# End stage of a fused attention and channel-mix kernel: last four heads' sums in one chain, first tile's mix moved to GpSimd, its squares to ScalarE

## The diff under test

Group 7's sums are made for its four heads at once in place of two pairs, behind tile 0's transposes in place of around them. The oT of groups 6 and 7 go side by side into `ps_bg`, and one reciprocal, one multiplication and one addition of VectorE serve both. The statistics of tile 1 are cut at half the columns in place of three quarters. The receptance's mix of tile 0 moves from two VectorE instructions to four of GpSimd, its squares move from VectorE to ScalarE, and its output is sigmoid times value plus h2, with the sigmoid made by ScalarE and the addition by GpSimd. The key matmuls run with the contraction chunk as the outer loop. Each of the three outputs has a semaphore of its own.

```diff
@@ -156,2 +156,3 @@
         relu, kaT = sb("relu", [P, NC, TQ]), sb("kaT", [P, NC, TQ])
+        sigmoid, weighted = sb("sigmoid", [P, C]), sb("weighted", [P, NC, P])
         tanh, gated, y = sb("tanh", [P, NQ, C]), sb("gated", [P, NQ, C]), sb("y", [P, NQ, C])
@@ -176,2 +177,3 @@
         halo_q_bank = unit_bank[Q1][:, TQ:TQ + NC]
+        oT_bank = (GROUPS - 1) * (ps_bg[:, 0:P],) + (ps_bg[:, P:2 * P],)
         pv_bank = (GROUPS - 3) * (ps_pv[:, 0:P],) + (ps_mx[1][:, 0:P], ps_pv[:, 0:P], st_bank[0][:, 0:P])
@@ -223,3 +225,4 @@
         fr_full, tanh_done = sem("fr_full"), sem("tanh_done")
-        fv_full, gated_ready, y_ready, out_done = sem("fv_full"), sem("gated_ready"), sem("y_ready"), sem("out_done")
+        fv_full, gated_ready, y_ready, out_done = sem("fv_full"), sem("gated_ready"), sems("y_ready", 3), sem("out_done")
+        sigmoid_ready, weighted_ready = sem("sigmoid_ready"), sem("weighted_ready")
 
@@ -241,3 +244,3 @@
 
-        PV_DONE = [NT * (G + 1) for G in range(GROUPS - 1)] + [NT * (GROUPS - 1 + STEPS_OF)]
+        PV_DONE = [NT * (G + 1) for G in range(GROUPS)]
 
@@ -313,3 +316,3 @@
             for n, (t, cols, _) in enumerate(fv_pieces):
-                sp.wait_ge(y_ready, n + 1)
+                sp.wait_ge(y_ready[n], 1)
                 nc.sync.dma_start(out[:, t, cols], y[:, t, cols]).then_inc(out_done, 16)
@@ -425,4 +428,17 @@
                     rstd2_of(0)
+            pool.wait_ge(mu_loaded, 16)
+            for c in range(NC):
+                pool.wait_ge(d_ready, c + 1)
+                nc.gpsimd.tensor_scalar(weighted[:, c, :], dT[:, c, own(0)], mu_c[:, 0, c:c + 1], None, ALU.mult
+                                        ).then_inc(weighted_ready, 1)
+            for c in range(NC):
+                pool.wait_ge(weighted_ready, c + 1)
+                nc.gpsimd.tensor_tensor(xrT[:, c, own(0)], weighted[:, c, :], ynT[:, c, own(0)], ALU.add
+                                        ).then_inc(r_mixed, 1)
             rstd2_of(1)
 
+            pool.wait_ge(gated_ready, 1)
+            pool.wait_ge(h2_ready[0], NG)
+            nc.gpsimd.tensor_tensor(y[:, 0, :], gated[:, 0, :], h2[:, 0, :], ALU.add).then_inc(y_ready[0], 1)
+
 
@@ -561,4 +577,9 @@
             relu_of(0)
+            for c in range(NC):
+                act.wait_ge(relu_done, c + 1)
+                nc.scalar.activation(kaT[:, c, own(0)], relu[:, c, own(0)], ACT.Square).then_inc(squared, 1)
             tanh_of(0)
             yT_out(1, 0)
+            act.wait_ge(tanh_done, 1)
+            nc.scalar.activation(sigmoid[:], tanh[:, 0, :], ACT.Copy, bias=0.5, scale=0.5).then_inc(sigmoid_ready, 1)
             relu_of(1)
@@ -643,4 +664,6 @@
 
-                cols = slice(0, (NG - 1) * GH * D) if piece == 0 else slice((NG - 1) * GH * D, C)
-                dve.wait_ge(h2_ready[t], NG - 1 + piece)
+                late = NQ if t else 1
+                edge = (NG - late) * GH * D
+                cols = slice(edge, C) if piece else slice(0, edge)
+                dve.wait_ge(h2_ready[t], NG if piece else NG - late)
                 nc.vector.bn_stats(stats2[:, t, piece, :], h2[:, t, cols]).then_inc(ln2_stats, 1)
@@ -665,2 +688,17 @@
 
+            def last_two_groups():
+
+                t, cols, both = 1, slice(C // 2, C), slice(GROUPS - 2, GROUPS)
+                heads = ps_bg[:, 0:2 * P].rearrange("p (h w) -> p h w", h=2 * GH)
+                ratios = rden[:, both, :].rearrange("p g h -> p (g h)")
+                dve.wait_ge(full["oT"], GROUPS)
+                nc.vector.reciprocal(ratios, heads[:, :, D]).then_inc(rden_ready, 1)
+                dve.wait_ge(rden_ready, len(GROUPS_OF_DVE) - 1)
+                nc.vector.tensor_tensor(attn[:, t, cols].rearrange("p (h d) -> p h d", h=2 * GH), heads[:, :, 0:D],
+                                        ratios.unsqueeze(2).broadcast_to([P, 2 * GH, D]), ALU.mult
+                                        ).then_inc(taken["oT"], 2)
+                dve.wait_ge(taken["oT"], GROUPS)
+                nc.vector.tensor_tensor(h2[:, t, cols], attn[:, t, cols], h_known[:, t, cols], ALU.add
+                                        ).then_inc(h2_ready[t], 2)
+
             def residual(G):
@@ -755,5 +793,2 @@
 
-            def mix_r(t, c):
-                mixed(0, t, c, xrT, r_mixed)
-
             def square(t):
@@ -764,2 +799,9 @@
 
+            def gate_whole(n):
+
+                t, cols, bank = fv_pieces[n]
+                dve.wait_ge(sigmoid_ready, 1)
+                dve.wait_ge(fv_full, n + 1)
+                nc.vector.tensor_tensor(gated[:, t, cols], sigmoid[:], bank, ALU.mult).then_inc(gated_ready, 1)
+
             def gate(n):
@@ -776,3 +818,3 @@
                 nc.vector.scalar_tensor_tensor(y[:, t, cols], gated[:, t, cols], 0.5, h2[:, t, cols],
-                                               ALU.mult, ALU.add).then_inc(y_ready, 1)
+                                               ALU.mult, ALU.add).then_inc(y_ready[n], 1)
 
@@ -803,15 +845,7 @@
 
-            denominators(GROUPS - 2)
-            weigh(GROUPS - 2)
-            residual(GROUPS - 2)
             mix_k(0)
-            denominators(GROUPS - 1)
             statistics(1, 0)
-            weigh(GROUPS - 1)
-            mix_r(0, 0)
-            residual(GROUPS - 1)
-            mix_r(0, 1)
+            last_two_groups()
             statistics(1, 1)
             norm2_centre(1)
-            square(0)
             norm2_scale(1)
@@ -820,6 +854,5 @@
             for c in range(NC):
-                mix_r(1, c)
-            gate(0)
+                mixed(0, 1, c, xrT, r_mixed)
+            gate_whole(0)
             square(1)
-            finish(0)
             gate(1)
@@ -960,3 +993,4 @@
                     before, j = tasks[n - 1]
-                    pe.wait_ge(taken[before], j + 1)
+                    if (kind, i) != ("oT", GROUPS - 1):
+                        pe.wait_ge(taken[before], j + 1)
                 if kind == "mT":
@@ -967,3 +1001,3 @@
                     pe.wait_ge(pvT_ready, i + 1)
-                    last = nc.tensor.transpose(ps_bg[:, 0:P], pvT[:, i % 2, :], ident[:])
+                    last = nc.tensor.transpose(oT_bank[i], pvT[:, i % 2, :], ident[:])
                 if kind == "halo_s":
@@ -1008,3 +1042,3 @@
 
-            def key_mixing(t, i):
+            def key_mixing(t):
                 pe.wait_ge(w_loaded[WF], 16)
@@ -1012,5 +1046,7 @@
                     pe.wait_ge(k_mixed, NC * t + c + 1)
-                    last = mm(fk_bank[t][i], wT[:, WF, c, i * P:(i + 1) * P], xkT[:, c, own(t)],
-                              start=(c == 0), stop=(c == NC - 1))
-                last.then_inc(fk_full, 1)
+                    for i in range(NC):
+                        last = mm(fk_bank[t][i], wT[:, WF, c, i * P:(i + 1) * P], xkT[:, c, own(t)],
+                                  start=(c == 0), stop=(c == NC - 1))
+                        if c == NC - 1:
+                            last.then_inc(fk_full, 1)
 
@@ -1095,13 +1131,8 @@
                     shared(kind, i)
-            for pair in range(STEPS_OF):
-                for kt in range(NT):
-                    weighted_sums(GROUPS - 1, kt, range(pair * PAIR, (pair + 1) * PAIR))
-                    if pair == 0 and kt == 1:
-                        for kind, i in SHARED_AT[STEPS, END]:
-                            shared(kind, i)
-                        transpose_norm2(0)
-            for kind, i in SHARED_AT[STEPS + STEPS_OF, MIDDLE]:
+            transpose_norm2(0)
+            for kt in range(NT):
+                weighted_sums(GROUPS - 1, kt)
+            for kind, i in SHARED_AT[STEPS, END] + SHARED_AT[STEPS + STEPS_OF, MIDDLE]:
                 shared(kind, i)
-            for i in range(NC):
-                key_mixing(0, i)
+            key_mixing(0)
             keep_warm(8, st_bank[3])
@@ -1112,4 +1143,3 @@
             keep_warm(8, st_bank[3])
-            for i in range(NC):
-                key_mixing(1, i)
+            key_mixing(1)
             receptance(1)
```

## The computation

```python
h = one_hot(x) @ e                                   # (4, 512, 256); ids beyond the table give 0
n = layernorm(h)
q, k, v = (n @ W.T for W in (Wq, Wk, Wv))            # 16 heads of 16
h = h + softmax(q k^T / sqrt(256)) v                 # attention over all 512 tokens
z = layernorm(h); z_prev = z shifted by one token
xr = mu_r * z + (1 - mu_r) * z_prev
xk = mu_k * z + (1 - mu_k) * z_prev
out = h + sigmoid(xr @ W_r) * (square(relu(xk @ W_k)) @ W_v)
```

## Baseline

| what | value |
|---|---|
| time, median of 3 runs | 72.29 us (72.25 to 72.52) |
| the profiled execution | 72.32 us |
| spans of its eight cores | 69.4 to 70.4 us; the rows below are of core 7, 70.4 us |
| granted TensorE clock | 0.992 to 1.000 of 2.4 GHz |
| busy share: TensorE, VectorE, ScalarE, GpSimd | 88, 69, 49, 41% |
| weighted sums of group 6, four heads at a time, 32 matmuls (core 7) | 1.08 us |
| last sums' copy into `pvT` on ScalarE (core 7) | starts 59.42, takes 0.27 us |
| value of tile 0, keep_warm of 8, key and receptance of tile 1 (core 7, in the chain that ended last) | 0.87, 0.45, 0.96 and 0.86 us |

### One profiled run, no edit

How to read it: one execution, slowest core, us unless ns; L and a number is a source line. 1 busy time by engine, 2 the same in 40 slices (tenths; PEclk the granted TensorE clock), 3 DMA queues, 4 the chain that set the end, 5 groups by cost and what they waited for, 6 DMA issues and landing times.

```text
span 69.4 us, 1872 instructions; the slowest of 8 cores (69.4 to 70.4 us)
## 1 busy us (share of the span) xinstructions
PE 61.1 (88%) x716; PEld 45.4 (65%) x716; DVE 48.2 (69%) x127; ACT 34.1 (49%) x70; POOL 28.8 (41%) x62
## 2 busy tenths in 40 slices
PE   0899999999589699999799999999999997979940
PEld 0899998899435126876445666665558955958920
DVE  2285499057999986726698578787765859878860
ACT  0070447785430017647175897874859854321410
POOL 5188765277099270200202064738778066030000
PEclk9999999999999999999999999999999999999998
DMA  0779531416778654120513050000000000000022
GB/s 0 53 217 188 139 85 21 131 32 157 213 209 230 167 126 128 35 76 1 156 22 130 0 151 12 5 1 5 11 0 1 9 0 0 0 0 0 0 76 76
DMA packets 5082, 4.96 MB, mean 72 GB/s; under 512 B 978, under 2 KB 4082, under 8 KB 5074
## 3 DMA queue, kind: packets, MB, share of 16 engines
q1 hardware_dynamic: 4722, 3.94, 22.0%
q0 software_dynamic: 352, 0.92, 5.4%
HBM read 2.18 MB, written 0.26 MB: 35 GB/s over the span
## 4 chain that ended last, share of the span: by engine, by line
PE 60%; DVE 19%; issue 7%; POOL 5%; ACT 4%; POOLq 1%; DVEq 0%
PE ps_mx L837 13%; DVE neg_max L637 10%; PE ps_st L926 10%; PE ps_mx L898 7%; PE ps_pv L946 7%; PE ps_st L866 4%; ACT probs L539 3%; PE ps_mx L857 3%; DVE halo_q_heads L621 2%; PE ps_st L847 2%; DVE k_rest L607 2%; PE ps_bg L968 2%; PE ps_bg L857 2%; DVE k_part L600 1%; POOL rden L399 1%
## 5 line engine op out<-in xcount | busy, mean ns | idle before, releaser
L637 DVE TENSOR_REDUCE neg_max<-ps_mx 128x1 f32<-128x512 f32 x32 | 20.5, 684 | 6.7 <-PE ps_mx L898 6.7
L539 ACT ACTIVATE probs<-ps_st 128x1024 f32<-128x1024 f32 x16 | 16.2, 1021 | 2.9 <-PE ps_st L926 2.4
L837 PE MATMUL ps_mx<-ident_b 128*128 128x128 bf16 x110 | 9.1, 263 | 1.9 <-POOL ident_b L325 1.9
L837 PEld LDWEIGHTS ps_mx<-ident_b 128*128 128x128 bf16 x110 | 8.8, 123 | 1.9 <-POOL ident_b L325 1.9
L926 PE MATMUL ps_st<-q_stack,k_stack 98*128 98x128 bf16 (+1 forms) x128 | 9.8, 220 | 0.0
L898 PE MATMUL ps_mx<-k_stack,q_stack 96*128 96x512 bf16 x28 | 9.1, 382 | 0.7 <-DVE neg_max L637 0.5
L926 PEld LDWEIGHTS ps_st<-q_stack,k_stack 98*128 98x128 bf16 (+1 forms) x128 | 7.9, 99 | 1.9 <-issue 1.6
L355 POOL CAST m_part<-neg_max 128x4 bf16<-128x4 f32 x8 | 1.5, 187 | 17.2 <-DVE neg_max L637 17.2
L946 PE MATMUL ps_pv<-probs,v_aug 128*32 128x128 f32 x192 | 7.5, 278 | 0.1
L946 PEld LDWEIGHTS ps_pv<-probs,v_aug 128*32 128x32 f32 x192 | 4.6, 109 | 2.6 <-issue 2.0
L473 ACT COPY mT<-ps_bg 8x128 bf16<-8x128 bf16 x7 | 1.8, 253 | 7.1 <-PE ps_bg L964 7.1
(11 more groups left out here) (151 smaller groups left out, 109.8 us busy)
## 6 DMA issues: line engine op xcount, KB each, us to landing
wT<-w SPq DMA_DIRECT2D x6, 256.0 KB, 2.9
k_stack<-k_part SPq DMA_DIRECT2D x10, 128.0 KB, 2.4
q_stack<-q_part SPq DMA_DIRECT2D x10, 64.0 KB, 2.1
k_stack<-k_part POOLq DMA_DIRECT2D x2, 128.0 KB, 2.6
q_stack<-q_part POOLq DMA_DIRECT2D x2, 64.0 KB, 2.2
q_stack<-mT SPq DMA_DIRECT2D x8, 2.0 KB
out<-y SPq DMA_DIRECT2D x1, 128.0 KB, 1.8
out<-y SPq DMA_DIRECT2D x2, 64.0 KB, 1.5
```

Source lines behind the costliest of these rows:

```text
L539: nc.scalar.activation(probs[:, first:first + PAIR].rearrange("p h t q -> p (h t q)"), ps_st[s % 2][:].rearrange("p h t q -> p (h t q)"), ...
L637: nc.vector.tensor_reduce(neg_max[:, n:n + 1], ps_mx[n % 2][:], AX.X, ALU.max, negate=True).then_inc(mx_reduced, 1)
L837: mm(bank[:, 0:P], ident_b[:], ident_b[:], start=True, stop=True)
```

## Measured

Change in run time: -0.54%.

The changed kernel took 71.94 us (median of 22 runs, 71.69 to 72.83), the kernel before in the same rounds 72.39 us (22 runs, 72.12 to 72.74). The ratio, worked out from the runs and not as the quotient of the two medians, is 0.9946, with a 95% interval of 0.9927 to 0.9964: 0.4 us faster. The forecast was 71.92 us. Ratios and the means of core spans leave out slow executions, in most of which at least one core's granted clock was 0.976 in place of about 1.000; all other figures keep them.

A forecast was written before the change was run, and what follows sets the result against it. Tile 1's chain from last sums to norm was taken to set the end: variance 0.4 us earlier, part given back by GpSimd, transposes 0.2 to 0.45 us earlier, all gained. Forecast 71.92 us, range 71.55 to 72.5.

The forecast's parts named there:

- The sums and the chain: Tile 1's end: last sums end near 59.0 us, joint reciprocal starts at 59.85, variance near 61.35 instead of 61.79.
- GpSimd's mix: Tile 0's receptance mix on GpSimd: 0.4 to 0.6 us each, four end at 61.3 to 61.7 us, giving part back.
- The feared case: GpSimd's multiplication by a column costs 1.23 us, mix ends after 62.5, time about 73.0 us; chance of slower 0.14.
- Whatever brings the transposes forward is gained whole: TensorE runs almost gapless from tile 1's transposes to the outputs, so their 0.2 to 0.45 us lead is kept whole.
- the output's addition lies off the path: Squares, sigmoid and the output's addition, moved to other engines, lie off the path; no size given.

## Looking back

### Why the prediction was right, and which step of it was wrong

The forecast was 71.92 us and the measured time is 71.94 us, but the path between did not run as forecast: one step failed, and a gain that nobody had forecast filled its place. That the number was met is luck. All moments below are counted from the end of the last exponential, medians of eight cores; "the stage" runs from there to VectorE's last instruction.

**Main cause of the measured outcome.** The gain comes with summing the last four heads at once, behind tile 0's transposes, together with one joint chain for the last two groups. That part alone on the kernel before gave a ratio of 0.9930 (0.9885 to 0.9975), the whole change 0.9946 (0.9927 to 0.9964). It does not come through the shorter stage, though: with that part alone the stage takes 10.78 us instead of 11.06, but the mean core span is 69.92 us beside 69.97 us of the kernel before. It comes through what lies behind the span, as eleven traces show it, without a run that changed this alone. A last fetch of 16 KB of instructions starts 1.75 to 1.88 us behind a core's last instruction in the kernels without that part and 0.97 to 1.44 us in those with it, and where it ends late it sets the device time (72.32 us in the profiled execution before). All else in the change gives together a loss of 0.25 us in the stage (11.03 us with the whole change), and nothing that the time shows.

**The sums and the chain: right.** It was forecast that four heads at a time would end the sums 0.3 us earlier, that the joint reciprocal would start 0.3 us earlier and the variance 0.4 us earlier. Measured from the last exponential, the sums end at 1.60 instead of 1.99 us, the reciprocal starts at 2.50 instead of 2.84 us, and the variance at 4.09 instead of 4.46 us. The chain itself (reciprocal to variance) went from 1.62 to 1.59 us only; the gain was made before it, on TensorE. It had been put at 1.5 us.

**GpSimd's mix: right in size.** It was forecast that its four instructions would cost 0.4 to 0.6 us each, so that the receptance of tile 0 and the reciprocal root would give part of the gain back, with tile 1's transposes 0.2 to 0.45 us earlier. The two products took 0.60 and 0.61 us, the two additions 0.45 and 0.41 us, the transposes came 0.35 us earlier. The feared case, a product of 1.2 us, did not come about. The move was hardly worth making: with the mix back on VectorE the transposes came only 0.06 us later and the stage ended 0.06 us later, since VectorE's two mixes fit into the gaps between dependent instructions.

**"Whatever brings the transposes forward is gained whole", and "the output's addition lies off the path": wrong.** This is the step that failed, and it failed twice. The lead of 0.34 us was still there when tile 1's receptance ended (9.03 instead of 9.37 us), and at VectorE's last instruction it was 0.03 us. GpSimd's addition for the first output, 0.72 us, is itself waited for by nobody in this stretch, but VectorE's first square of tile 1 ran beside it and took 0.67 us in place of 0.29 us, and TensorE's value matmuls wait for the squares. With that addition delayed until the squares were done, and nothing else changed, the two squares took 0.52 us together instead of 0.87, and the stage ended at 10.72 us instead of 11.03 us. That is 0.31 us, all of what had been lost in the stage. The rival reason, the new order of the key matmuls, is ruled out: alone on the kernel before it left the stage at 11.06 us, and in the run with the late addition it was still in place.

Nor is a shorter stage a shorter time. With that addition delayed, the mean core span was 70.03 us beside 69.98 us of the kernel before, although the stage was 0.34 us shorter; SyncE's issues of the outputs, which follow, were held until 0.28 to 0.39 us behind the end of the instruction fetch in 7 of 8 cores. That the fetch is what holds them is read from the traces and not tested.

The lengthened square ended 0.15 us behind the end of GpSimd's addition on every core, which looks like a wait and not like two engines at a slower pace. In the kernel before, VectorE's first subtraction for tile 0 took 0.39 instead of 0.28 us beside a multiplication of GpSimd, and its first instruction of tile 0's key mix 0.40 instead of 0.34 us beside an addition; both ended 0.15 us behind GpSimd's instruction too, on every core. The Trainium skill, page "SBUF — State Buffer", section "SBUF: two separate sides", says that a VectorE instruction with two SBUF inputs and a GpSimd instruction that reads SBUF contend for one pair of ports, held by whichever starts first for its whole instruction. By that rule the square, which reads `relu` twice, would be blocked to the end of the addition of `gated` and `h2`; the trace agrees, with 65.66 us for the end of the one and 65.50 us for the end of the other on core 7. It doesn't bear the rule out everywhere: VectorE's residual addition, also of two SBUF tiles, started at 59.90 us beside GpSimd's second product, which ran to 60.14 us, and took its usual 0.29 us.

**What filled the gap.** With 0.03 us in the stage, and cores that end 13.09 us after the last exponential instead of 13.05, the kernel should have been as fast as before. The 0.4 us are outside the recorded spans. Over 80 executions of the kernels that have the sums and the chain, the device time stands 1.82 us above the longest core span on average, and above 1.9 us in 7 of them; over 136 executions of those that don't (the kernel before, and it with three changes that leave its stage alone) it is 2.23 us, and above 1.9 us in 93. In the 22 rounds that gave 71.94 us no spans of the kernel before were recorded but those of one execution, so that its share there is inferred and not measured. Ruled out as its cause: the number of TensorE's instructions (three fewer in the kernel before: 2.25 us; two more in the changed one: 1.85 us), the four further semaphores, the outputs' own semaphores and the place of the tiles (2.36 us), and the key order (2.23 us). It comes with the sums and the chain (1.83 us with these alone), and the traces show through what: in all eleven profiled executions the device time is, within 0.02 us, the larger of the longest span plus 1.82 us and the end of the latest late fetch less 0.25 us. The fetch decided in three of the five traces of the first kind and in three of the six of the second, but it ends 2.66 to 3.18 us behind the core's last instruction in the first and 1.88 to 2.46 us in the second, so that it adds more, and more often, in the first. The two constants are fitted, and no run moved the fetch by itself. Why it starts earlier with the sums and the chain stays open.

**Chances.** The gain of 0.5% is clear of noise (0.9927 to 0.9964) but small, so that 0.52 for faster and 0.34 for the same was about fair. The range of 71.55 to 72.5 us held the time, though by luck: 0.31 us of the forecast gain were lost in the stage, and about as much came from behind the spans.

### What to carry to other kernels

When work moves to an idle engine, ask not only who waits for it but what runs beside it on the engine that it shares something with: an addition that nobody waited for lengthened a square from 0.29 to 0.67 us, and one more wait on that addition took the lost 0.31 us out of the stage again. A short instruction that fills the gap between two dependent ones costs little where it is: taking two mixes of 0.30 and 0.34 us off the chain won 0.06 us. And align traces at an event of the stage (here the last exponential) before comparing, hold the sum of the stages against the measured time, and look outside the spans when they don't agree: a stage shortened by 0.28 us left the spans as they were, and a fetch of instructions behind the last instruction decided the time.

### What the runs showed of the hardware that was not expected

- VectorE's square of 128x128 float32, both inputs in SBUF: 0.29 us alone, 0.67 us beside GpSimd's addition of 128x256, and it ended 0.15 us after that one.
- GpSimd's product of 128x128 with a column took 0.60 us, its addition of two 128x128 tiles 0.41 to 0.45 us.
- Beside GpSimd's product with a column, on the other hand, VectorE's addition of two 128x128 tiles took its usual 0.29 us.
- Device time less longest core span is not a constant: 1.76 to 1.85 us in 22 runs of one kernel, up to 3.2 us in another with the same start and nearly the same end. In the traces it is 1.81 or 1.82 us unless a fetch of 16 KB of instructions behind a core's last instruction ends late; then the device time is that end less 0.25 us.
- When that fetch comes during the outputs, SyncE's issue of an output, 0.33 to 0.35 us otherwise, took up to 1.30 us and ended 0.28 to 0.39 us behind it.
- The end stage repeats within 0.03 us on all eight cores, while its start differs by up to 1 us between the cores of the profiled execution before the change.
